# An attention and FP4 feed-forward block on one core: unread products between the first products, loads regrouped, engine orders redrawn

## The edit

It adds 19 unread products in seven groups between TensorE's first real ones. It gives the codes and w_qkv a semaphore each, so that the code difference waits for the codes alone and `qk_weights` for w_qkv; it loads w_v ahead of w_down, and lets x of batch 2 and all loads behind it wait for the gate weights. The gate weights are quantised before the up weights, and gate products come before up products. In all five lists the order of the operations and the PSUM banks are new, up to the last batch; apart from the unread products and one more preload of ScalarE's table the lists hold the same operations.

```diff
 # SyncE
             sp.dma_start(x_all[:, 1, :], x_v[1]).then_inc(x_in[1], 16)
-            sp.wait_ge(x_in[0], 16)
+            sp.wait_ge(gate_in, 32)
             sp.dma_start(x_all[:, 2, :], x_v[2]).then_inc(x_in[2], 16)
...
 # ScalarE
-            act.dma_start(code_sb[:, :], code_t).then_inc(codes_in, 16)
-            act.dma_start(wqk_raw[:, :, :], w_qkv[0:2 * D, :].rearrange("(s p) k -> p s k", p=P)).then_inc(codes_in, 16)
+            act.dma_start(code_sb[:, :], code_t).then_inc(code_in, 16)
+            act.dma_start(wqk_raw[:, :, :], w_qkv[0:2 * D, :].rearrange("(s p) k -> p s k", p=P)).then_inc(wqk_in, 16)
+            act.dma_start(wqkv_t[:, QC + HC:], w_qkv[2 * D:3 * D, :]).then_inc(wv_in, 16)
             act.dma_start(w_raw[:, 2 * FFP:], w_down).then_inc(down_in, 16)
-            act.dma_start(wqkv_t[:, QC + HC:], w_qkv[2 * D:3 * D, :]).then_inc(wv_in, 16)
...
+            act.wait_ge(wy_done, 2)
+            act.wait_ge(unread_done, 4)
+            w_square(1, 3).then_inc(wsq_done, 1)
...
 # GpSimd
-            pool.wait_ge(codes_in, 32)
+            pool.wait_ge(code_in, 16)
             code_difference().then_inc(cdiff_done, 1)
             pool.wait_ge(wr_done, 1)
-            w_scaled(1).then_inc(wy_done, 1)
+            w_scaled(0).then_inc(wy_done, 1)
...
-            pool.wait_ge(wgrid_done, 1)
-            w_dequant(1).then_inc(wdq_done, 1)
             pool.wait_ge(xr_done, 1)
             x_scaled(0).then_inc(yx_done, 1)
...
             x_scaled(1).then_inc(yx_done, 1)
+            pool.wait_ge(wgrid_done, 2)
+            w_dequant(1).then_inc(wdq_done, 1)
             pool.wait_ge(qx_done, 1)
             x_dequant(0).then_inc(xq_done, 1)
...
 # TensorE
             unread_products(18, 0).then_inc(unread_done, 1)
...
             pe.wait_ge(unread_done, 1)
+            pe.wait_ge(wqk_in, 16)
             pe.wait_ge(codebd_done, 1)
             qk_weights(0).then_inc(wqk_done, 1)
+            unread_products(3, 3).then_inc(unread_done, 1)
             pe.wait_ge(wv_in, 16)
             pe.wait_ge(wqkev_done, 1)
             qkv_product(0, 0).then_inc(qkv_done, 1)
+            pe.wait_ge(unread_done, 2)
+            unread_products(2, 3).then_inc(unread_done, 1)
             pe.wait_ge(xn_done, 2)
-            x_transpose(1, 3).then_inc(xnT_done, 1)
+            x_transpose(1, 4).then_inc(xnT_done, 1)
+            pe.wait_ge(unread_done, 3)
+            unread_products(2, 3).then_inc(unread_done, 1)
+            pe.wait_ge(kmax_done, 1)
+            k_max_transpose(5).then_inc(kmaxT_done, 1)
+            pe.wait_ge(xnt_done, 2)
+            qkv_product(1, 6).then_inc(qkv_done, 1)
+            pe.wait_ge(knegmax_done, 1)
+            unread_products(3, 5).then_inc(unread_done, 1)
+            k_shift(0).then_inc(kshift_done, 1)
+            pe.wait_ge(unread_done, 5)
+            unread_products(3, 5).then_inc(unread_done, 1)
+            pe.wait_ge(wgrid_done, 2)
             pe.wait_ge(wdq_done, 1)
-            w_transpose(1, 4).then_inc(wT_done, 1)
...
+            w_transpose(0, 3).then_inc(wT_done, 1)
...
             pe.wait_ge(xq_done, 1)
...
+            xq_transpose(0, 3).then_inc(xqT_done, 1)
             pe.wait_ge(wev_done, 2)
...
+            unread_products(3, 2).then_inc(unread_done, 1)
+            pe.wait_ge(kexp_done, 2)
+            unread_products(3, 6).then_inc(unread_done, 1)
+            pe.wait_ge(xqev_done, 1)
+            gate(0, 1, 3).then_inc(gate_done, 1)
+            pe.wait_ge(unread_done, 8)
+            gate(0, 2, 6).then_inc(gate_done, 1)
...
-            up(0, 1, 1).then_inc(up_done, 1)
-            up(0, 0, 0).then_inc(up_done, 1)
```

More of the change, by code:

```diff
@@ L964, in _ @@
+            w_square(2, 7).then_inc(wsq_done, 1)
+            act.wait_ge(gate_done, 1)
+            silu(0, 1, 1, 3).then_inc(silu_done, 1)
             x_normalised_act(3).then_inc(xn_done, 1)
             act.wait_ge(gate_done, 3)
-            silu(0, 1, 1, 7).then_inc(silu_done, 1)
+            silu(0, 3, 1, 0).then_inc(silu_done, 1)
+            act.wait_ge(xnT_done, 3)
+            x_evict(2, 5).then_inc(xnt_done, 1)
+            act.wait_ge(stats_done, 8)
+            negative_mean(4, 8).then_inc(negmean_done, 1)
@@ L991, in _ @@
[L991 to L997 removed]
+            q_relu(2, 2).then_inc(qrel_done, 1)
+            act.wait_ge(guess_done, 2)
+            guess_square(4, 8).then_inc(gsq_done, 1)
+            act.wait_ge(gate_done, 6)
@@ L1038, in _ @@
-            act.wait_ge(wT_done, 3)
-            w_evict(2, 1).then_inc(wev_done, 1)
+            act.wait_ge(qkv_done, 4)
+            v_evict(3, 3).then_inc(vev_done, 1)
+            q_relu(3, 3).then_inc(qrel_done, 1)
+            act.wait_ge(gate_done, 10)
+            act.wait_ge(h_done, 6)
+            silu(2, 3, 1, 2).then_inc(silu_done, 1)
+            act.wait_ge(hrec_done, 2)
+            h_rscale(0, 2, 2).then_inc(hr_done, 1)
+            act.wait_ge(gate_done, 11)
+            silu(2, 2, 1, 5).then_inc(silu_done, 1)
@@ new lines, in _ @@
+            h_rscale(0, 0, 2).then_inc(hr_done, 1)
+            silu(2, 0, 1, 1).then_inc(silu_done, 1)
+            act.wait_ge(gate_done, 12)
+            silu(2, 1, 1, 7).then_inc(silu_done, 1)
+            nc.scalar.preload_act_table_set(LOG_SET)
+            act.wait_ge(ocodes_done, 2)
+            act.wait_ge(kshift_done, 4)
+            k_exp(3, 3).then_inc(kexp_done, 1)
+            act.wait_ge(xrec_done, 5)
+            x_rscale(4).then_inc(xr_done, 1)
+            act.wait_ge(yh_done, 1)
@@ new lines, in _ @@
+            act.wait_ge(xqT_done, 5)
+            xq_evict(4, 0).then_inc(xqev_done, 1)
+            v_evict(4, 5).then_inc(vev_done, 1)
+            act.wait_ge(xqev_done, 5)
+            act.wait_ge(yx_done, 6)
+            x_square(5, 0).then_inc(sqx_done, 1)
+            act.wait_ge(gate_done, 17)
+            silu(4, 0, 1, 4).then_inc(silu_done, 1)
+            q_relu(4, 5).then_inc(qrel_done, 1)
+            act.wait_ge(silu_done, 17)
+            act.wait_ge(qh_done, 3)
+            h_square(1, 2, 2, 3).then_inc(sqh_done, 1)
@@ new lines, in _ @@
+            silu(4, 1, 1, 2).then_inc(silu_done, 1)
+            silu(4, 3, 1, 1).then_inc(silu_done, 1)
+            nc.scalar.preload_act_table_set(LOG_SET)
+            act.wait_ge(silu_done, 18)
+            q_exp(3, 2).then_inc(qexp_done, 1)
+            act.wait_ge(kshift_done, 5)
+            k_exp(4, 5).then_inc(kexp_done, 1)
+            act.wait_ge(qh_done, 4)
+            act.wait_ge(yh_done, 5)
+            h_square(2, 2, 2, 3).then_inc(sqh_done, 1)
+            act.wait_ge(oT_done, 3)
@@ L1110, in _ @@
+            o_evict(2, 0).then_inc(ot_done, 1)
+            hq_evict(1, 1, 1).then_inc(hqev_done, 1)
+            act.wait_ge(gate_done, 20)
+            silu(4, 2, 1, 1).then_inc(silu_done, 1)
+            hq_evict(1, 0, 7).then_inc(hqev_done, 1)
+            act.wait_ge(yh_done, 6)
+            act.wait_ge(silu_done, 20)
+            h_square(2, 0, 2, 0).then_inc(sqh_done, 1)
             act.wait_ge(xrec_done, 7)
             x_rscale(6).then_inc(xr_done, 1)
-            silu(4, 2, 1, 7).then_inc(silu_done, 1)
@@ L1202, in _ @@
+            silu(6, 1, 1, 3).then_inc(silu_done, 1)
+            h_rscale(4, 0, 2).then_inc(hr_done, 1)
+            act.wait_ge(silu_done, 25)
+            act.wait_ge(qn_done, 5)
+            h_square(3, 0, 2, 2).then_inc(sqh_done, 1)
+            act.wait_ge(gate_done, 27)
+            silu(6, 0, 1, 1).then_inc(silu_done, 1)
+            act.wait_ge(gate_done, 28)
+            silu(6, 3, 1, 4).then_inc(silu_done, 1)
+            silu(6, 2, 1, 0).then_inc(silu_done, 1)
             act.wait_ge(hrec_done, 11)
@@ new lines, in _ @@
+            h_square(5, 2, 2, 1).then_inc(sqh_done, 1)
+            act.wait_ge(hrec_done, 12)
+            h_rscale(5, 0, 2).then_inc(hr_done, 1)
+            act.wait_ge(gate_done, 30)
+            silu(7, 2, 1, 5).then_inc(silu_done, 1)
+            act.wait_ge(h_done, 21)
+            silu(7, 1, 1, 4).then_inc(silu_done, 1)
+            x_evict(7, 7).then_inc(xnt_done, 1)
+            act.wait_ge(silu_done, 30)
+            h_square(4, 0, 2, 4).then_inc(sqh_done, 1)
+            act.wait_ge(gate_done, 31)
@@ L1226, in _ @@
-            silu(7, 2, 1, 2).then_inc(silu_done, 1)
-            act.wait_ge(hrec_done, 12)
-            h_rscale(5, 0, 2).then_inc(hr_done, 1)
+            den_guess(5, 0).then_inc(denguess_done, 1)
+            hq_evict(3, 0, 1).then_inc(hqev_done, 1)
+            act.wait_ge(hqT_done, 18)
+            hq_evict(4, 3, 5).then_inc(hqev_done, 1)
+            act.wait_ge(hqev_done, 18)
+            q_exp(6, 5).then_inc(qexp_done, 1)
+            act.wait_ge(qkv_done, 8)
+            q_relu(7, 6).then_inc(qrel_done, 1)
@@ new lines, in _ @@
+            k_max_negated(5).then_inc(knegmax_done, 1)
+            dve.wait_ge(xn_done, 3)
+            x_absmax(2).then_inc(xabs_done, 1)
+            dve.wait_ge(kexp_done, 1)
```

(79 more changed lines are left out.)

1833 lines of the change are left out of this document (832 added, 1001 removed).

## What the kernel has to compute

```python
xn = _layernorm(x, axis=-1)
# attention: 16 heads of 8; two codes a head
q = einsum('bhtd,hcd->bhtc', q, code) * scale ; k = the same with k
q = softmax(q) * scale
k_exp = exp(k - max(k, axis=2))
kv = cumsum(k_exp x v, axis=2) / (cumsum(k_exp, axis=2) + 1e-9)
attn = (q . kv) @ w_out.T
# feed-forward: every operand is rounded to FP4 in blocks of 16 and back
h = silu(fp4_linear(xn, w_gate)) * fp4_linear(xn, w_up)     # 352 wide
ffn = fp4_linear(h, w_down)
return x + attn + ffn
```

## The kernel as it stood

| | before |
|---|---|
| median of 2 runs | 131.84 us |
| the profiled execution's own time | 131.59 us |
| its span in the profile | 129.9 us |
| TensorE busy | 120.8 us (93%) |
| VectorE busy | 119.5 us (92%) |
| GpSimd busy | 115.4 us (89%) |
| ScalarE busy | 108.0 us (83%) |
| share of the chain that ended last: TensorE, ScalarE | 70%, 18% |

### Profiler output for the unedited kernel

One profiled execution on the slowest core, in us unless ns is written; L12 is line 12 of the kernel. 1 busy time (PEld: TensorE's weight loads), 2 busy tenths in 40 slices (PEclk: granted clock), 3 DMA queues, 4 the chain that ended last, 5 costly groups with the idle time before them and its releaser, 6 DMA issues.

```text
span 129.9 us, 2347 instructions
## 1 busy us (share of the span) xinstructions
PE 120.8 (93%) x777; PEld 99.4 (77%) x777; DVE 119.5 (92%) x267; ACT 108.0 (83%) x268; POOL 115.4 (89%) x120
## 2 busy tenths in 40 slices
PE   3977879999979999999999999999999999999992
PEld 3975665756845688996779678989857899999992
DVE  2799999989999999999999999999999999999931
ACT  0589999999999999999999899979897685765540
POOL 5377979998999999999999999999999999997930
DMA  4993000000000000000000400000120000003122
GB/s 99 282 376 137 0 3 3 5 3 0 0 0 0 0 5 0 0 0 0 0 8 0 162 0 0 0 3 5 56 105 0 0 5 0 0 0 122 57 90 58
DMA packets 4363, 5.14 MB, mean 40 GB/s; under 512 B 576, under 2 KB 2432, under 8 KB 4352
## 3 DMA queue, kind: packets, MB, share of 16 engines
q1 hardware_dynamic: 3264, 4.44, 10.0%
q10 hardware_dynamic: 1088, 0.56, 1.4%
HBM read 2.90 MB, written 2.10 MB: 38 GB/s over the span
## 4 chain that ended last, share of the span: by engine, by line
PE 70%; ACT 18%; DMA 4%; POOL 4%; ACTq 1%; issue 1%; DVE 0%
PE ps L591 17%; PE ps L519 13%; PE ps L516 11%; PE ps L573 8%; PE ps L581 5%; DMA wqk_raw<-w_qkv 4%; PE ps L383 4%; ACT silu_sb L522 3%; PE ps L474 2%; PE ps L473 2%; ACT xn L357 2%; PE ps L509 2%; ACT L522 2%; PE ps L428 2%; PE ps L405 2%; PE ps L375 1%
## 5 line engine op out<-in xcount | busy, mean ns | idle before, releaser
L591 PE MATMUL ps<-wd_t,hq_t 128*128 128x128 f32 x192 | 25.3, 276 | 0.0
L591 PEld LDWEIGHTS ps<-wd_t,hq_t 128*128 128x128 f32 x192 | 23.6, 192 | 0.8
L516 PE MATMUL ps<-wg_t,xq_t 128*128 128x352 f32 x64 | 23.2, 470 | 0.2
L519 PE MATMUL ps<-wu_t,xq_t 128*128 128x352 f32 x64 | 23.0, 468 | 0.4 <-ACT silu_sb L522 0.3
L539 POOL TENSOR_TENSOR yh<-h,h_r 128x704 f32<-128x704 f32 (+1 forms) x18 | 22.6, 1254 | 0.3 <-ACT h_r L536 0.3
L569 POOL TENSOR_TENSOR hq<-qh,h_max 128x704 f32<-128x704 bf16 (+1 forms) x17 | 21.6, 1279 | 0.6 <-DVE qh L552 0.6
L425 POOL TENSOR_TENSOR kv<-kv 128x288 f32<-128x288 f32 x24 | 19.1, 797 | 1.4 <-DVE kv L420 0.8
L577 ACT ACTIVATE hq_t<-ps 128x384 f32<-128x384 f32 x32 | 14.9, 491 | 5.3 <-PE ps L573 5.2
L468 POOL TENSOR_TENSOR o_codes<-kv,q_n 128x1024 f32<-128x1024 f32 x8 | 15.8, 1970 | 1.0 <-DVE q_n L464 1.0
L525 DVE TENSOR_TENSOR h<-silu_sb,ps 128x352 f32<-128x352 f32 (+1 forms) x26 | 14.9, 592 | 0.1
L519 PEld LDWEIGHTS ps<-wu_t,xq_t 128*128 128x128 f32 x64 | 10.8, 190 | 5.5 <-ACT silu_sb L522 1.3
(11 more groups left out here) (120 smaller groups left out, 279.5 us busy)
## 6 DMA issues: line engine op xcount, KB each, us to landing
x_all<-x SPq DMA_DIRECT2D x8, 256.0 KB, 4.9
out<-out_sb SPq DMA_DIRECT2D x7, 256.0 KB, 2.0
out<-out_sb SPq DMA_DIRECT2D x4, 64.0 KB, 1.6
w_raw<-w_down ACTq DMA_DIRECT2D x1, 176.0 KB, 4.8
w_raw<-w_up ACTq DMA_DIRECT2D x1, 128.0 KB, 3.1
w_raw<-w_gate SPq DMA_DIRECT2D x1, 128.0 KB, 3.2
wqk_raw<-w_qkv ACTq DMA_DIRECT2D x1, 128.0 KB, 4.9
wqkv_t<-w_qkv ACTq DMA_DIRECT2D x1, 64.0 KB, 4.5
```

Of the source, the lines that this page charges most:

```text
L516: return nc.tensor.matmul(ps[:, k, 0:FF], xq_t[:, b % 2, t * P:(t + 1) * P], wg_t[:, :], start=True, stop=True)
L519: return nc.tensor.matmul(ps[:, k, 0:FF], xq_t[:, b % 2, t * P:(t + 1) * P], wu_t[:, :], start=True, stop=True)
L591: last = nc.tensor.matmul(ps[:, k, t * P:(t + 1) * P], hq_t[:, b % 2, t, c * P:(c + 1) * P], wd_t[:, c * P:(c + 1) * P], start=(first and ...
```

## Expected

From 44 us on the kernel was taken as bound by TensorE. From 131.8 us, less 0.3 for the loads and 0.6 for gates before ups, plus 0.2 for added products, it predicted 131.1 us, range 128.7 to 133.9.

## Measured

Change in run time: +0.51%.

| | before | after |
|---|---|---|
| median | 132.12 us (42 runs) | 132.73 us (43 runs) |
| ratio | | 1.0051, 95% interval 1.0035 to 1.0068 |
| own time of the profiled execution | 131.59 us | 132.88 us |
| its span | 129.9 us | 131.1 us |
| TensorE, VectorE, GpSimd, ScalarE busy | 120.8, 119.5, 115.4, 108.0 us | 124.1, 119.3, 115.8, 110.9 us |

The ratios in this document leave out runs more than 1.5% above the fastest of their kernel. The change costs half a per cent: a loss that 43 runs resolve, and well inside 2%. Of ScalarE's 2.9 us more, 2.6 are two additional table loads of 1.28 us, nine at the silus instead of eight and one more preload.

A forecast was written before the change was run, and what follows sets the result against it.

The forecast's parts named there:

- This part can only move as a whole: Stretch from 44 us on, TensorE busy 16.00 of 16.00 us to 60: nothing removed, so only its start and the last batch's drain matter.
- The tail, put at zero: Last batch's drain: the new order of the tail was expected to change the time by zero, give or take 1 us.
- 0.6 us from the gates now coming before the ups: FFN order: gate products ahead of up products let silu start sooner, a gain of 0.6 us.
- 0.3 us from the loads: Opening: separate semaphores, w_v first and later x held back bring the first projection 0.8 us earlier; 0.3 us counted as gain.
- The products about fit, 0.2 us: TensorE, 8 to 17 us: thirteen added products need 2.9 us against 2.85 idle, six mostly stand beside an eviction; 0.2 us charged.
- the strongest way to the other side: Opening: products at 0.33 us sit before real ones, the saturated stretch starts 2.3 us later, giving 134.1 us.
- the 0.33 us that I had read for one of the 18 products: First unread products on TensorE: 18 (36 instructions) took 5.97 us, 0.33 us each; 0.22 at the pace of later matmuls.

## Review

### Why the prediction was wrong

The prediction was 131.1 us, a gain of 0.5%; the change took 132.73 us against 132.12, a loss of 0.5% (ratio 1.0051, 1.0035 to 1.0068). The time lies in the range given, which was 5.2 us wide; the direction is wrong.

The main cause of the loss is the new order of operations in the five engines' lists, and it takes effect between 44 and 48 us. With the orders alone, without the added products and the new loads, the kernel took 0.71% more than before (0.41 to 1.01), as much as the whole change on the same chip (0.58%, 0.30 to 0.87). Six profiled executions with the new orders (the change twice, without its products, with the old loads, with the orders alone, and with two evictions moved, which did not help) did some 2.4 to 2.7 us of TensorE's real products in these 4 us; three with the orders of before did 3.8 or 3.9. (Ready transposes moved into the idle time brought it to 3.5, but the kernel gave that up again by 60 us.) TensorE is busy all the time from 48.5 to 120 us in both kinds, so that the lag stays to the end.

Point by point:

- "This part can only move as a whole; what can change the end is when that stretch begins." Right for what lies behind 48 us: the changed kernel is 1.5 us of real products behind there, 1.2 at 60 us, 1.0 at 100, 1.2 at the end. The tail, put at zero, was zero.
- "0.6 us from the gates now coming before the ups, so that silu starts sooner." This is the step that failed: I took 0.6 us off for the new order, and the orders alone cost 0.9 us (133.01 us against 132.12). The first silu did start at 20.70 us instead of 22.34. But ScalarE then ran 1.6 us of normalisation between it and the next, and its next load of the logarithm's table came at 24.59 us instead of 24.09. I had priced one exchange, gates before ups, and nothing else of new orders that cover all the 25 us up to the saturated stretch. What they did there was larger and of the other sign: the first rounding of h of batch 0 (scaling, square, rounding on three engines) started 3.2 us later, at 41.06 us instead of 37.88, and its banks 3 and 4 of PSUM came free at 46.00 us instead of 42.80. Before, two up products into these banks ran from 43.48 us on, while ScalarE evicted x of batch 3, and the gate behind them started at 44.67 us with TensorE never idle. In the new list they stand behind that gate, and nothing fills the time of the eviction, which on ScalarE waits behind the square of h and another eviction and ends at 45.02 us. TensorE was through with what stood ahead of the gate at 44.03 us, and idle for 1.04 us.
- "0.3 us from the loads." Nothing that could be made out: the loads and the separate waits alone took 0.9998 of before (0.9972 to 1.0024). The code difference came 1.0 us earlier, but the products behind it stand after the 18 first unread ones, and these ended at 7.8 to 9.3 us. The engine that I had not asked about was the one the path ran through.
- "The products about fit, 0.2 us." Not contradicted, in the new orders: the change with them took no more than the orders without (1.0058 and 1.0071, intervals overlapping), though 0.2 us is too little to be resolved. No gain can be made out either; the granted clock reads 1.00 with and without them. In the orders of before, however, 16 of them together with the loads cost 1.3% (0.8 to 1.8), and by the trace it was three groups standing between the dequantised w_gate and the transposes of x: these started at 18.14 us instead of 17.03 (17.71 with the loads alone, after a slower opening). So what I called the strongest way to the other side, products that stand in front of real ones, does happen, but belongs to another order than the one that the change has.

How far the cause is shown: that the orders carry the loss, and that it is made at 44 to 48 us, is measured. That a late first rounding can stop TensorE, and that nearly all of the wait is paid, was shown in the orders of before, where putting back that rounding alone made TensorE wait 2.95 us and cost 2.2% (1.6 to 2.9). That it is what costs the half per cent in the new orders is an inference and not shown: there the idle 1.04 us ended with ScalarE's eviction, and the first product into the rounding's banks began at about 46.4 us, after the rounding's end at 46.00, without a wait. Had the eviction come in time, the rounding would have held that product up at 46.0 us, so that, by this estimate, only some 0.3 us were to be won. Two repairs of TensorE's idle time there failed. With two evictions of ScalarE moved ahead the gate came 1.3 us sooner, and TensorE then waited 0.36 us for another eviction and 0.61 us for the rounding instead (ratio to before 1.0106); with ready transposes put into the idle time they were done there, but their eviction pushed the second half of the rounding back by 0.7 us, and TensorE waited 1.0 us in all at 49 and 54 us (1.0093). An earlier rounding in the new orders was not tried: its banks are taken by the projection of batch 3 until 43 us.

The Trainium skill, in "PSUM — Partial Sum Buffer", section "PSUM bank collisions raise a hardware error", says that the chip doesn't make one engine wait for another that is using the same bank, so that the program has to order them by semaphores. No run here leaves such a wait out. What the traces show is its price: the up products read none of the rounding's numbers and still wait for it, 2.95 us where it was put back alone.

### What to carry to other kernels

When all the lists are reordered at once, don't price the one exchange that has a name: look for the stretch where the bottleneck engine becomes saturated, ask what releases its last wait before that, and follow the releaser through the new lists of the other engines. A wait is put down to the engine that came last; take it away on paper and see who stands next, before calling it the cause. Count the bottleneck's remaining work at a few times in both traces: it says in one row where a difference was made, and whether the rest of the kernel gave any of it back.

### What the runs showed of the hardware

The first 36 matmul instructions, the 18 unread products that all kernels have, took from 5.63 to 7.10 us in eleven profiled executions (5.97 before, 6.65 after). The granted clock of these stretches reads 1.00, but the pace tells otherwise. Here is that line alone in the microsecond from 6 to 7 us, first in the kernel with the new orders without products and loads, then in a second execution of the changed kernel:

```profile
6.00:7.00 1.00, 1.00 (x12) 1.00 1.09 368
```

```profile
6.00:7.00 1.00, 1.00 (x6) 1.00 1.12 313
```

Twice the instructions in the same time, after the same 3.8 us of unbroken work: of the two levels, 2.4 and 1.2 GHz, the first has the pace of the upper one and the second that of the lower one, though both rows grant 1.00. In each trace these instructions start first 0.21 and then 0.11 us apart, and the step comes between 4.9 us (in the kernel with the new orders alone) and 8.1 us (in the one with the new loads alone); in the first profile of the kernel before it comes at 5.7 us. So the 0.33 us that I had read for one of the 18 products is a mean of the two paces, and the last 12 added instructions, in 1.50 us, have the faster one. The opening varies by up to 1.5 us by chance, and two single profiles can't be compared to better than that unless their openings agree; of the 1.2 us between the spans of the two profiled executions (129.9 and 131.1 us), up to 0.7 us (6.65 less 5.97) can be this. The Trainium skill, "TensorE: Matmul & The Clock Gate", section "What's actually happening", says that the number of slow matmuls at the start differs between runs of the same kernel; these traces agree: 5.63 to 7.10 us for the same 36 instructions.

Whether added products on an engine with idle time are free depends on the order around them: 19 cost nothing measurable in one order, and 16, with loads that alone cost nothing, took 1.3% in the other.
